# Self-attention of the third layer: one pipeline over token tiles, keys spread over heads, values as diagonal blocks

### What does this kernel compute?

```python
def _L2_xattn_ref(hidden_states, encoder_outputs, token_type_ids, position_ids, ...):
    vm = expert_mask(token_type_ids)[..., None]
    residual = hidden_states
    x = rms_norm(hidden_states, ln_in_w)
    mixed = jnp.where(vm, x @ v_qkv, x @ l_qkv)
    q, k, v = jnp.split(mixed, 3, axis=-1)
    q, k, v = (heads(q, NH, HD), heads(k, NH, HD), heads(v, NH, HD))   # NH = HD = 16
    q, k = apply_rotary(q, k, position_ids, l)
    ctx = sdpa(q, k, v, causal=True)
    ctx = ctx.transpose(0, 2, 1, 3).reshape(b, l, H)
    attn_out = jnp.where(vm, ctx @ v_dense, ctx @ l_dense)
    hidden_states = residual + attn_out
    ci = rms_norm(hidden_states, ln_post_cross_w)
    cq = heads(ci @ cq_w, NH, CHD)
    ...
```

### What was edited?

The four stages become one. The flags and the rotary table move into the feed-forward part of the layer before, two memsets of zeros go to GpSimd there, and four joins go away. Then a software pipeline of 11 steps runs over the 8 tiles: in step s TensorE turns the rotated queries and keys of tile s-1, projects tile s, transposes the softmax weights of tile s-2, makes the scores of tile s-1 and the sums of tile s-2, and applies the dense layer to tile s-3; the other engines follow the same steps.

The products have other shapes. Scores: now the keys are spread over heads (`KB`, 8 heads x 56 keys as 448 moving columns, zero outside a head's own channels), and the weights are 64 queries of one sequence; 4 products for a tile instead of 16, and a score row is one query with all 16 heads beside each other. Values: they are projected with 64 tokens as weights, even heads into the upper and odd heads into the lower half of the partitions, 16 products of 128 columns instead of 4 of 256, and four copies put them into `VB` as 2 x 2 diagonal blocks of heads. Sums: 16 products with 32 weight columns and 64 moving columns instead of 32, whose output has channels as rows (`OT`), which is what the dense layer needs; masking and transposing the context is left out. Dense: both sets of weights are applied beside each other (512 columns), and the flags choose in two residual operations of VectorE.

Below, the old functions that the kernel above shows are left out where they are replaced as a whole.

```diff
         QKT = QO_flat[:, 0:4096].rearrange("p (k n) -> p k n", k=4)
-        V = QO_flat[:, 4096:6144].rearrange("p (t d) -> p t d", t=NT)
-        QB = [QO_flat[:, at:at + 2048].rearrange("p (b k h q) -> p b k h q", b=2, k=2, h=8)
-              for at in (6144, 8192)]
-        SS_flat = [QO_flat[:, at:at + 1024] for at in (10240, 11264)]
-        SS = [x.rearrange("p (j b q) -> p j b q", j=8, b=2) for x in SS_flat]
-        ST = QO_flat[:, 12288:13312].rearrange("p (j r) -> p j r", j=8)
+        VB = QO_flat[:, 4096:8192].rearrange("p (b j c) -> p b j c", b=B, j=8)
+        KB = [QO_flat[:, at:at + 4 * HALF_ROWS].rearrange("p (b k n) -> p b k n", b=2, k=2)
+              for at in (8192, 8192 + 4 * HALF_ROWS)]
+        SS_flat = [QO_flat[:, at:at + 1024] for at in (11776, 12800)]
+        SS = [x.rearrange("p (h k) -> p h k", h=HEADS) for x in SS_flat]
         cosb, sinb = rope[:, 0:HD2], rope[:, HD2:2 * HD2]
         rotA = [A[:, i * 512:(i + 1) * 512] for i in range(2)]
...
+                self.rope = prod.take("dve") if l == 1 else None
                 self.down = [prod.take("dve") for _ in range(NT)]
         g1 = Gated(1)
-        rope_prod = prod.take("dve")
...
         in_norm = norm("rms", "L2_ln_in_w", None, True)
-        qk_prod, v_prod, rot_prod = {}, {}, {}
-        for t in range(NT):
-            qk_prod[t], v_prod[t] = prod.take("dve"), prod.take("act")
-            if t:
...
-        J = {"q0": 1, "l0": 2, "fused": 3, "l1q": 4, "l1": 5, "l1ff": 6, "flags": 7, "qkv": 8, "self": 9,
-             "l2q": 10, "l2": 11, "l2post": 12, "mlp": 13, "l3q": 14, "l3": 15, "l3ff": 16}
+        J = {"q0": 1, "l0": 2, "fused": 3, "l1q": 4, "l1": 5, "l2q": 6, "l2": 7, "l2post": 8, "mlp": 9,
+             "l3q": 10, "l3": 11, "l3ff": 12}
...
                 x.then_inc(s_made, 1)
+            if g.rope is not None:
+                pe_rope(e, on, g.rope)
             on.wait_ge(*prod.emptied[g.up[7, 1]])
             for t, i in enumerate(g.down):
...
+            if after:
+                join(e, on, after)
...
             dve_rows(e, on, g.ff_norm)
+            if g.rope is not None:
+                dve_flags(e, on, g.rope)
             dve_residual(e, on, g.down, g.l, n)
-            join(e, on, after)
+            if after:
+                join(e, on, after)
...
+            if g.rope is not None:
+                pool_background(e, on, g)
+            if after:
+                join(e, on, after)
...
+        def pool_background(e, on, g):
+            on.wait_ge(*prod.made[g.value[7, 1]])
+            e.memset(QO_flat[:, 4096:8192], 0.0).then_inc(s_back, 1)
+            for x in SS_flat:
+                e.memset(x, 0.0).then_inc(s_back, 1)
+        FRONT = NT + 3
+        def pe_front(e, on):
             pe_transposes(e, on, in_norm)
             norm_out(on, in_norm)
             on.wait_ge(s_w["l2q"], 64)
+            def projections(t):
+                on.wait_ge(s_rot, 3 * t)
+                for k in range(4):
+                    x = e.matmul(psum[0][:, :], XT[:, k, 128 * t:128 * t + 128], wqkv[:, k, 0:2 * D],
+                                 start=(k == 0), stop=(k == 3))
+                x.then_inc(s_qk, 1)
+                on.wait_ge(s_sco, t - 2)
+                on.wait_ge(s_val_out, 4 * t)
+                for b in range(2):
+                    for k in range(4):
+                        wv = wqkv[:, k, 2 * D:3 * D].rearrange("p (j h c) -> p h j c", h=2, c=HD2)
+                        for hh in range(2):
+                            x = e.matmul(psum[1][64 * hh:64 * hh + 64, 128 * b:128 * b + 128],
+                                         XT[:, k, 128 * t + 64 * b:128 * t + 64 * b + 64], wv[:, hh],
+                                         start=(k == 0), stop=(k == 3))
+                x.then_inc(s_val, 1)
+            def turn(t):
                 on.wait_ge(s_rot_sum, t + 1)
+                on.wait_ge(s_turned_out, t)
                 for k in range(4):
...
+            def scores(t):
+                on.wait_ge(s_sq, 4 * t + 4)
+                on.wait_ge(s_s1, 4 * (t - 1) + 2)
+                for k in range(2):
+                    for b in range(2):
+                        at = 128 * t + 64 * b
+                        x = e.matmul(psum[3 + k][64 * b:64 * b + 64, 0:HALF_ROWS], QKT[:, k, at:at + 64],
+                                     KB[t % 2][:, b, k, :], start=True, stop=True)
+                x.then_inc(s_ssc, 1)
+            def weights(t):
+                on.wait_ge(s_s2, 3 * t + 3)
+                on.wait_ge(s_scp, 2 * t)
+                for j in range(8):
+                    x = e.transpose(psum[5 + j // 4][:, 128 * (j % 4):128 * (j % 4) + 128],
+                                    SS_flat[t % 2][:, 128 * j:128 * j + 128], ident)
+                x.then_inc(s_stp, 1)
+            def sums(t):
+                on.wait_ge(s_scp, 2 * t + 2)
+                on.wait_ge(s_val_out, 4 * min(t + 3, NT))
+                on.wait_ge(s_sco, t)
                 for b in range(2):
                     for j in range(8):
+                        at = 64 * (2 * (j // 4) + b)
+                        x = e.matmul(psum[1][32 * (j % 4):32 * (j % 4) + 32, at:at + 64], VB[:, 2 * t + b, j, :],
+                                     ST[t % 2][:, j, 64 * b:64 * b + 64], start=True, stop=True)
                 x.then_inc(s_scx, 1)
+            def dense(t):
+                on.wait_ge(s_sco, t + 1)
+                on.wait_ge(s_res, 2 * t)
+                for k in range(2):
+                    both = wden.rearrange("p (m k) n -> p k m n", k=2)
+                    x = e.matmul(psum[7][:, :].rearrange("p (m n) -> p m n", m=2), OT[:, k, 128 * t:128 * t + 128],
+                                 both[:, k], start=(k == 0), stop=(k == 1))
+                x.then_inc(s_den, 1)
+            for s in range(FRONT):
+                if 1 <= s <= NT:
+                    turn(s - 1)
+                if s < NT:
+                    projections(s)
+                if 2 <= s < NT + 2:
+                    weights(s - 2)
+                if 1 <= s <= NT:
+                    scores(s - 1)
+                if 2 <= s < NT + 2:
+                    sums(s - 2)
+                if s >= 3:
+                    dense(s - 3)
             pe_transposes(e, on, cross_norm)
             norm_out(on, cross_norm)
             on.wait_ge(s_w["l2a"], 48)
...
+        def act_front(e, on):
+            act_root(e, on, in_norm.var)
+            act_masked_rows(e, on, in_norm)
+            on.wait_ge(s_back, 3)
+            for s in range(FRONT):
+                if 1 <= s <= NT:
+                    t = s - 1
+                    on.wait_ge(s_turned, t + 1)
+                    e.copy(QKT[:, :, 128 * t:128 * t + 128],
+                           psum[2][:, :].rearrange("p (k n) -> p k n", k=4)).then_inc(s_turned_out, 1)
+                if 2 <= s < NT + 2:
+                    rows = SS[s % 2][:, :, 0:S]
+                    on.wait_ge(s_s1, 4 * (s - 2) + 4)
+                    e.activation(rows, rows, ACT.Exp).then_inc(s_se, 1)
+                if s < NT:
+                    on.wait_ge(s_val, s + 1)
+                    for b in range(2):
+                        for hh in range(2):
+                            half = slice(64 * hh, 64 * hh + 64)
+                            e.copy(VB[half, 2 * s + b, :, HD2 * hh:HD2 * hh + HD2],
+                                   psum[1][half, 128 * b:128 * b + 128].rearrange("p (j c) -> p j c", j=8)
+                                   ).then_inc(s_val_out, 1)
+                if 2 <= s < NT + 2:
+                    t = s - 2
+                    on.wait_ge(s_stp, t + 1)
+                    on.wait_ge(s_scx, t - 1)
+                    for n in range(2):
+                        e.copy(ST[t % 2][:, 4 * n:4 * n + 4, :],
+                               psum[5 + n][:, :].rearrange("p (j r) -> p j r", j=4)).then_inc(s_scp, 1)
+                    on.wait_ge(s_scx, t + 1)
+                    e.copy(OT[:, :, 128 * t:128 * t + 128],
+                           psum[1][:, 0:256].rearrange("p (k n) -> p k n", k=2)).then_inc(s_sco, 1)
+            act_root(e, on, cross_norm.var)
+            join(e, on, J["l2q"])
+        def self_spread(ap):
+            return ap.rearrange("p (h o) -> p h o", o=1).to_broadcast([128, HEADS, S])
+        def dve_front(e, on):
+            dve_rows(e, on, in_norm)
+            dve_norm_out(e, on, in_norm)
+            on.wait_ge(s_back, 3)
+            cb = cosb.rearrange("p (o c) -> p o c", o=1).to_broadcast([128, 32, HD2])
+            qk = psum[0][:, :].rearrange("p (h c) -> p h c", c=HD2)
+            def rotate(t):
+                on.wait_ge(s_qk, t + 1)
+                on.wait_ge(s_turned, t - 1)
+                e.tensor_tensor(rotA[t % 2].rearrange("p (h c) -> p h c", c=HD2), qk, cb, ALU.mult).then_inc(s_rot, 1)
+                for d in range(2):
+                    e.tensor_tensor(
```

(210 more changed lines are left out.)

52 lines of the change are left out of this document (16 added, 36 removed).

### What does the profiler show before the change?

How to read it: one execution, slowest core, us unless ns; L and a number is a source line. 1 busy time by engine, 2 the same in 40 slices (tenths; PEclk the granted TensorE clock), 3 DMA queues, 4 the chain that set the end, 5 groups by cost and what they waited for, 6 DMA issues and landing times.

```text
span 2645.8 us, 41180 instructions
## 1 busy us (share of the span) xinstructions
PE 2493.3 (94%) x16122; PEld 2019.7 (76%) x16122; DVE 1551.8 (59%) x4209; ACT 1256.9 (48%) x2116; POOL 582.2 (22%) x665
## 2 busy tenths in 40 slices
PE   7779999999999988988999999899899999999998
PEld 4646999999998667965666666555499999999975
DVE  3247777777776133346666666521577777777740
ACT  2125555555554211116677777520455555555521
POOL 0014434444440014100000000000144444343200
PEclk8789999999999996579999999899899999999999
DMA  8620111111111000000000100110011111111010
GB/s 268 169 67 18 53 42 39 54 42 39 53 39 49 33 18 1 1 24 24 25 24 25 36 25 1 56 59 32 6 39 42 40 53 44 49 41 54 13 48 14
DMA packets 36096, 116.23 MB, mean 44 GB/s; under 512 B 4599, under 2 KB 18527, under 8 KB 35535
## 3 DMA queue, kind: packets, MB, share of 16 engines
q1 hardware_dynamic: 33438, 101.30, 12.6%
q10 hardware_dynamic: 2464, 12.29, 1.8%
HBM read 112.66 MB, written 0.92 MB: 43 GB/s over the span
## 4 chain that ended last, share of the span: by engine, by line
PE 86%; DVE 9%; ACT 3%; DMA 1%; issue 1%; POOL 0%; ACTq 0%; SPq 0%; POOLq 0%; DVEq 0%
PE bank L871 18%; PE bank L858 17%; PE bank L883 11%; DVE n_scores L1638 4%; PE bank L1519 4%; PE bank L1506 4%; PE bank L1531 3%; PE bank L1747 3%; PE bank L1091 2%; PE bank L1076 2%; PE bank L515 2%; PE bank L694 2%; PE bank L1275 2%; PE bank L1084 2%; PE bank L1757 2%; PE bank L1256 2%
## 5 line engine op out<-in xcount | busy, mean ns | idle before, releaser
L932 ACT CAST p_T_high<-bank 125x512 fp32r<-125x512 f32 x672 | 350.9, 595 | 516.1 <-PE bank L883 516.0
L1005 DVE TENSOR_TENSOR p_T_low<-bank,p_T_high 125x512 fp32r<-125x512 f32 x672 | 422.7, 685 | 257.2 <-ACT p_T_high L932 257.1
L971 DVE CUSTOM_DVE_ANT_0 scores<-bank,mask 128x500 f32<-128x500 f32 x672 | 418.3, 672 | 1.4 <-PE bank L858 1.4
L942 ACT ACTIVATE scores<-scores,row_max 128x1500 f32<-128x1500 f32 x224 | 353.5, 1578 | 9.8 <-DVE row_max L976 9.8
L871 PE MATMUL bank<-p_T_high,keys_nat_high 125*128 125x256 f32 (+1 forms) x1152 | 346.2, 301 | 1.7 <-ACT inverse L939 1.7
L871 PE MATMUL bank<-p_T_high,keys_nat_low 125*128 125x256 f32 (+1 forms) x1152 | 346.1, 300 | 0.0
L871 PE MATMUL bank<-p_T_low,keys_nat_high 125*128 125x256 f32 (+1 forms) x1152 | 345.9, 300 | 0.0
L883 PE MATMUL bank<-ident,scores 128*125 128x128 f32 x2688 | 331.7, 273 | 2.3 <-ACT scores L942 2.3
L883 PEld LDWEIGHTS bank<-ident,scores 128*125 128x125 f32 x2688 | 319.5, 188 | 5.0 <-ACT scores L942 4.8
L1638 DVE CUSTOM_DVE_ANT_0 n_scores<-bank,n_zeros 112x500 f32<-112x500 f32 x384 | 237.5, 675 | 127.5 <-PE bank L1506 127.5
L858 PE MATMUL bank<-keys_T_high,q_stage_high 128*128 128x500 f32 x672 | 281.7, 419 | 10.5 <-DVE q_stage_low L948 6.9
(11 more groups left out here) (195 smaller groups left out, 3465.0 us busy)
## 6 DMA issues: line engine op xcount, KB each, us to landing
ctx_T<-in_ctxT SPq DMA_DIRECT2D x32, 750.0 KB, 4.3
ctx_nat<-in_ctx SPq DMA_DIRECT2D x32, 672.0 KB
q_and_o<-in_ctxT SPq DMA_DIRECT2D x16, 750.0 KB, 9.2
n_ctx_T<-in_ctxT SPq DMA_DIRECT2D x16, 750.0 KB, 4.2
q_and_o<-in_ctx ACTq DMA_DIRECT2D x16, 672.0 KB
mask_bytes<-in_mask SPq DMA_DIRECT2D x32, 187.5 KB, 5.1
weights<-in_L_W SPq DMA_DIRECT2D x4, 1024.0 KB, 9.4
ctx_nat<-in_ctx SPq DMA_DIRECT2D x32, 78.0 KB
```

Source lines behind the costliest of these rows:

```text
L932: e.copy(PTs[0][g % 2][0:KP, 4 * c:4 * c + 4, lo:lo + 128], psum[3 + c][0:KP, :].rearrange("p (k r) -> p k r", k=4)).then_inc(s_eh, 1)
L942: e.activation(SB[s % 2], SB[s % 2], ACT.Exp, bias=mx[:, s % 4, 3:4], accum_out=mx[:, s % 4, 4:5]).then_inc(s_ex, 1)
L971: e.tensor_tensor_reduce(out=SB[u % 2][:, c * CHK:(c + 1) * CHK], in0=psum[c][:, 0:CHK], in1=mb[:, c * CHK:(c + 1) * CHK], scale=1.0, scal ...
L1005: e.tensor_tensor(low, psum[3 + c][0:KP, :].rearrange("p (k r) -> p k r", k=4), high.bitcast(F32), ALU.subtract).then_inc(s_el, 1)
```

### What were the times without the change?

| what | value |
| --- | --- |
| median of 3 runs | 2646.31 us (2641.35 to 2652.53) |
| the profiled execution's own time | 2647.61 us |
| its span in the trace | 2645.8 us |
| mean granted TensorE clock, share of full speed | 0.948 |
| TensorE busy (matmuls) | 2493.3 us, 94% of the span |
| VectorE, ScalarE, GpSimd busy | 1551.8, 1256.9, 582.2 us |
| share of TensorE in the chain of work that ended last | 86% |

### Faster or slower?

Faster: a run takes 4.1% less time than it did.

| what | before | after |
| --- | --- | --- |
| median, us | 2645.97 (2641.35 to 2652.53) | 2540.84 (2532.09 to 2543.35) |
| ratio | | 0.959, 95% interval 0.9566 to 0.9614 |
| the profiled execution's own time, us | 2647.61 | 2532.09 |
| span in the trace, us | 2645.8 | 2530.3 |
| mean granted TensorE clock | 0.948 | 0.978 |

The kernel is 105 us faster by the medians. VectorE, ScalarE and GpSimd are busy for about as long as before; TensorE is busy for 109 us less.

The account below looks back on a forecast made before the run. TensorE was taken to bound the stage: some 204 us replaced by 118 us (eight steps 98, filling and draining about 17, lower clock some 3), plus 4 us from flags and joins, saves 90 us: 2556 us, range 2540 to 2592.

Parts of the forecast that it names:

- TensorE's price for a tile: TensorE's work on one tile in the new self-attention at full clock: projections, dense layer, scores, values, sums and transposes, together 11.8 us.
- the 32 records of the sums: Sum products of one tile in the new self-attention, on TensorE: about 1.8 us.
- eight steps of 12.3 us: Pipeline over the eight tiles: sharing may stretch a step to 12.3 us; eight steps make 98 us.
- The allowance for shared use: Pipeline step: VectorE and GpSimd fit under 12 us, though sharing may stretch a step to 12.3 us.
- Filling and draining: Ends of the pipeline: about 17 us, and a clock below full in those gaps some 3 us.
- Flags and joins: Around the replaced self-attention stages: flags with joins give back about 4 us more.
- The cross norm and queries behind: Behind the self-attention's context and dense layer: the cross norm stays as it was, no saving claimed.
- 86 + 4: Whole saving: some 204 us replaced by 118 us, plus 4 us from flags with joins, 90 us saved.
- The rival: Pipeline's clock stays at 0.50: a step costs about 24 us, kernel ends at 2660 us; slower was given 0.03.

### Why was the prediction right in its mechanism and short in its size?

The forecast was 2556 us, between 2540 and 2592. The median measured is 2540.84 us, at the lower edge; the ratio of 0.959 on 2645.97 us gives 2538, just below it. The direction and the mechanism held (TensorE bounds the pipeline at the full clock, and the softmax fits beside it), and the gain was larger than forecast: 105 us instead of 90.

The step that failed is one term of TensorE's price for a tile: the forecast put the 32 records of the sums at 1.8 us, and they took 0.58. With 0.58 in its place the forecast's own sum, eight steps of 12.3 us, would have been 10 us shorter and the kernel 2546 us. The four full steps hold 4.9 us of these 10. In the other steps the chain is mostly the softmax's: with the sums issued twice a full step grew by 0.45 us, but the whole part from the first projection to the last residual by no more than 1.5 us.

The main cause of the outcome is that the third layer's self-attention with its projections and dense layer went from 203.8 to 111.5 us, and it has two parts of different kinds. The first is the new products. With them alone, in stages as before and with scores made one tile ahead in two sets of banks as before, that part took 143.7 us and the kernel 2580.5 us: 60 of the 92 us. From the first scores to the last context the time fell from 126.7 to 66.2 us there, the dense layer, which no longer masks and transposes the context, from 26.1 to 17.7, and the projections up to the first scores grew from 50.9 to 59.9. The old products kept TensorE busy for 15.1 us a tile at half the clock; the new ones need 3.25 us a tile at the full clock (scores 1.65, transposes 1.02, sums 0.58), so the softmax on VectorE and ScalarE, 6.9 us a tile, became the limit of the stage. The second is the pipeline, 143.7 to 111.5 us: the projections and the dense layer fill TensorE while the softmax runs, and a full step of 10.95 us has no gap.

What the old stage's price was made of: to a large part the clock. When the old kernel got further products of 512 columns into its self-attention, the granted clock there rose from 0.50 to 1.00, the old products of a tile fell from 15.1 to 8.4 us, and the kernel took 2643.6 us in a single execution, no longer than before, with 57 us more to do. So 6.7 us a tile, an estimate of 54 us over eight tiles, was the half clock. In the pipeline the clock is 1.00, and in stages the new products ran at a mean of 0.74 and TensorE was no longer what the stage waited for. Whether the pipeline owes its full clock to the new shapes or to the projections and the dense layer that now stand between them is not shown: no run has the old products in a pipeline.

Point by point:

- The price of a step on TensorE, forecast 11.8 us, measured 10.95. Projections of queries and keys 3.4 forecast and 3.44 measured, values 1.8 and 1.90, scores 1.7 and 1.65, dense 1.7 and 1.91, twelve transposes 1.3 and 1.46: right within 0.21 us. The sums were mis-sized: 1.8 us forecast, 0.58 measured. The forecast gave 32 records of 64 columns the price that it gave the value projection's 32 records of 128 columns. An estimate from the old full-width projections comes close to what was measured: 3072 columns in two records each took 5.16 us, so a record of 64 columns would take 54 ns, and a quarter of it, 13 ns, if four column groups work at once. The sums took 18 ns a record, and with the sums issued twice a step grew by 0.45 us, 14 ns a record.
- The allowance for shared use, 12.3 instead of 11.8 us a step, was not needed. VectorE was busy 8.5 us a step (8.8 forecast), GpSimd 5.9, and TensorE had no gap in the four full steps. At 10.95 us eight steps would be 87.6 us, where the forecast had 98.
- Filling and draining, 20 us forecast with 3 us for a lower clock in them, is then the rest of the 111.5, 23.9 us. Only four of the eleven steps are full; in the others the chain is the softmax's, and the last three run at a mean clock of 0.72.
- Flags and joins: 4 us forecast, 4.8 measured.
- The cross norm and queries behind were forecast unchanged and took 10.0 us instead of 12.8. Of these 2.8 us, 1.7 are the cross queries' products (4.91 and 3.26 us) at a granted clock of 0.83 instead of 0.74 in that stretch. The rest goes with a load of ScalarE's table, 1.28 us, which stood in the chain before and in the pipeline is done 8 us ahead of its use. In the two traces with the pipeline the stretch took 10.0 and 9.8 us, in the five of the staged and old orders 12.8 to 13.7.
- These sum to 92.3 + 4.8 + 2.8 = 99.9 us, where the forecast had 86 + 4. The 5 us up to the medians' 105 are not shown to come from the change: the lengths of untouched stretches differ by up to 5 us (cross-attention) and 11 us (the beginning) from trace to trace.
- The rival, a clock that stays at half speed in the pipeline, did not come: it was 1.00 from the first projection to 1031 us, the end of the full steps.

The Trainium skill, TensorEngine Tiling (Array Packing), section Theoretical Speedup, gives up to four times the speed for a small dimension of 32, here the weight columns, and up to twice for 64. The rows agree: the sums with 32 weight columns took 14 to 18 ns a record where the full-width rate gives 54, and the scores with 64 took 206 where it gives 376. The same page of the Trainium skill, section Instruction Overhead, says that a matmul of one column takes as long as one of 60 because of a fixed overhead of about 60 cycles. At 2.4 GHz that would be 25 ns, an estimate; at 14 to 18 ns from record to record, records that go to different groups do not pay it one after the other, and how long a single matmul of one column takes no run here shows.

### What carries over to other kernels?

When a stage shows TensorE busy nearly all the time at a granted clock of 0.50, do not take its busy time for its work: price its products at both levels, because a change of what runs in the stage can give back the clock as well as the columns. Turn small products so that what is long streams and what is short is the weight, split over column groups; then ask which engine limits the stage, and lay that engine's chain under the TensorE work of other tiles. Price short products into column groups by their columns and their share of the array, not by their count; here that estimate gave 13 ns a record where 14 to 18 were measured, and the count had given three times the price.

### What did the runs show of the hardware that was not expected?

In the old self-attention the granted clock was 1.00 until TensorE waited for the first tile's queries (2.7 of 8 us busy from 1007 to 1015), then 0.50 from 1015 to 1138 although TensorE's records filled 103.7 of 106 us from 1032 on. Busy time of the kernel before around the fall (stretch, its us, five engines with instructions, granted clock, DMA):

```profile
1007.00:1015.00 8.00, 2.72 (x16) 2.04 (x14) 1.32 (x3) 1.58 (x3) 5.02 (x5) 0.99 0.00 0
1015.00:1032.00 17.00, 14.41 (x67) 14.27 (x68) 6.92 (x9) 2.23 (x2) 11.79 (x11) 0.50 0.00 0
```

It rose again after the stage, where full-width products of 256 columns ran (0.91 from 1152 to 1168). With products of 512 columns added, the clock fell after the same wait too, but came back: it was 0.57 from 1014 to 1018 and 1.00 from 1018 to 1030. The first four added records took 3.37 us, where four later took 1.72 to 1.98, and the scores right behind them were at their full-clock length.

```profile
1014.65 3.37 PE bank L1256 x4
1018.02 1.73 PE bank L1258 x16
```

From 1030 on it stood at 1.00 in that stage; with fewer added it had a mean of 0.66, moving between the levels from tile to tile. The Trainium skill, TensorE: Matmul & The Clock Gate, section What's actually happening, says that the clock follows how busy TensorE has been; the stretch at 0.50 with 98% of busy records does not agree with reading that from the profile's busy share.

At 0.50 the old sums, 32 products of 16 columns, took 6.54 us a tile and at 1.00 3.94, more than half: these short products did not follow the clock alone, while the scores, 16 products of 56 columns, did, nearly (6.71 and 3.46).

With the same products in the same three stages, one bank for each product and no tile of scores ahead cost 38 us against two banks and one tile ahead (2618.3 and 2580.5 us); in the pipeline, with one bank for each product and other tiles' products between a bank's uses, the full steps had no gap on TensorE.
